# Gated results added to residual rows by the scatter, and output norm factors made in three groups

## The edit

There are two parts. In the experts, the gates of all (token, choice) pairs are written to a small HBM table. For each tile GpSimd gathers the 128 gates that its rows need (`gate_in`), ScalarE multiplies by them when it copies the third product out of PSUM, and the scatter adds the rows to `acc`, an HBM copy of the residual rows stored beforehand, with an add as the DMA's compute operation. Both rows of a token now go to the same row of `acc`. The load of `pair_out` and the sums on VectorE, ScalarE and GpSimd are removed; the output is copied from `acc`, HBM to HBM.

In the attention, the norm factors are made in three groups of chunks (8, 6 and 3), the first two inside the loop over the second part's chunks. The order in which the first part's squares are summed changes with it, three sums per chunk until chunk 11. The 20 transposes are split: 5, then two output products, 5 more, and the last 10 inside the pipeline over batches. The score and rank products use one PSUM bank each instead of two, and the output product's wait for the normed rows of an earlier batch becomes a wait for that batch's residual sum and statistics. The load of `w3` still waits for 15 transposes, which now end later.

```diff
+OUT_TURNS = {2: range(10, 15), 3: (15, 16), 4: (17, 18, 19)}
+GROUPS = ((0, NA, 0, 0), (NA, 6, 1, 0), (NA + 6, NB - 6, 1, 6))
+def sums_in(c):
+    if c < NA + 4:
+        return (c, 2 * (c - NA), 2 * (c - NA) + 1)
+    return (c,)
...
 # SyncE
+            sp.wait_ge(var_ready, 3 * B + 2)
+            by_row = acc[0:P * NTILE, :].rearrange("(p n) c -> p n c", n=NTILE)
+            sp.dma_start(by_row[:, 0:2 * B, :], h[:, 0:2 * B, :]).then_inc(acc_stored, 16)
...
+            sp.wait_ge(gate_ready, 1)
+            sp.dma_start(gates[0:TOPK * P * NTILE, :].rearrange("(p r) o -> p (r o)", p=P),
+                         gate[:, :, :].rearrange("p n k -> p (n k)")).then_inc(gates_stored, 16)
...
             for b in range(B):
-                sp.dma_start(got[:, TT * b:TT * (b + 1), :, :].rearrange("p n k c -> p n (k c)"),
-                             flat[at:at + TT * P, :].rearrange("(n p) c -> p n c", p=P)).then_inc(got_loaded[b], 16)
...
+                sp.dma_start(out[b, 1:T, :].rearrange("(t p) c -> p t c", p=P),
+                             by_row[:, 2 * b:2 * b + 2, :]).then_inc(stored, 16)
...
 # GpSimd
+            def gate_in(j):
+                last = 16 * j.n
+                if not isinstance(last, int) or last:
+                    apart(pool, gate_loaded, last)
+                apart(pool, pair_ready, j.n + 1)
+                nc.gpsimd.indirect_dma_start(
+                    out=gate_row[:, j.place:j.place + 1], out_offset=None, in_=gates,
+                    in_offset=bass.IndirectOffsetOnAxis(ap=gate_id[:, j.place:j.place + 1], axis=0)
+                    ).then_inc(gate_loaded, 16)
             def results_out(j):
...
                 nc.gpsimd.indirect_dma_start(
-                    out=pair_out, out_offset=bass.IndirectOffsetOnAxis(ap=pair_id[:, j.place:j.place + 1], axis=0),
-                    in_=ys[:, j.slot, :], in_offset=None).then_inc(ys_stored[j.slot], 16)
+                    out=acc, out_offset=bass.IndirectOffsetOnAxis(ap=acc_id[:, j.place:j.place + 1], axis=0),
+                    in_=ys[:, j.slot, :], in_offset=None, compute_op=ALU.add).then_inc(ys_stored[j.slot], 16)
...
 # ScalarE
-                nc.scalar.copy(ys[:, j.slot, :], ps[:, 6, 0:C]).then_inc(ys_ready, 1)
+                act.wait_ge(gate_loaded, 16 * j.n + 16)
+                nc.scalar.mul(ys[:, j.slot, :], ps[:, 6, 0:C], gate_row[:, j.place:j.place + 1]).then_inc(ys_ready, 1)
...
 # VectorE, in the loop over the second part's chunks
+                if c == NA + 3:
+                    means(0)
+                if c == NA + 4:
+                    factors(0)
+                if NA + 4 <= c < NA + 7:
+                    outputs_scaled(0, c - NA - 4)
+                if c == NA + 6:
+                    means(1)
+                if c == NA + 7:
+                    factors(1)
+                    outputs_scaled(1, 0)
+            means(2)
+            outputs_scaled(0, 3)
+            factors(2)
...
 # TensorE
-                ge(pe, x2_ready, b - 1)
+                if b >= 2:
+                    pe.wait_ge(var_ready, 2 * B + b)
...
+            for k in range(5):
+                turned_out(k)
             pe.wait_ge(wo_ready, 1)
             attn_out(0)
+            attn_out(1)
+            for k in range(5, 10):
+                turned_out(k)
             for b in range(B + 3):
-                if b < B:
+                if 1 <= b < B:
                     attn_out(b + 1)
                 if 1 <= b <= B + 1:
                     score(b - 1)
                 if b >= 2:
                     ranks(b - 2)
+                for k in OUT_TURNS.get(b, ()):
+                    turned_out(k)
```

More of the change, by code:

```diff
@@ L46, with turn_bank, sums_to @@
 EPS = 1e-6
+OUT_TURNS = {2: range(10, 15), 3: (15, 16), 4: (17, 18, 19)}
+def turn_bank(k):
+    return 6 + k % 2 if k < 10 else 5 + 2 * (k % 2)
+GROUPS = ((0, NA, 0, 0), (NA, 6, 1, 0), (NA + 6, NB - 6, 1, 6))
[3 more added lines that the diff above has]
+    return (c,)
+def sums_to(c):
+    return sum(len(sums_in(n)) for n in range(NA, c))
 class Steps:
@@ L120, in vit_block @@
         v_rows = nc.dram_tensor("v_rows", [G, HG, CH, TP], F32).ap()
-        pair_out = nc.dram_tensor("pair_out", [TOPK * (NTILE * P + 1), C], F32).ap()
+        acc = nc.dram_tensor("acc", [P * NTILE + P, C], F32).ap()
+        gates = nc.dram_tensor("gates", [TOPK * (P * NTILE + P), 1], F32).ap()
         ident = sb("ident", [P, P])
@@ L244, in vit_block @@
         hidT = cut(27140, [2, FF])
-        got = cut(0, [NTILE, TOPK, C])
         stats = sb("stats", [P, 2, 2, 6])
@@ L275, in vit_block @@
         zslot = sb("zslot", [P, E], I32)
-        gate = sb("gate", [P, TOPK, NTILE])
+        gate = sb("gate", [P, NTILE, TOPK])
         gexp = sb("gexp", [P, NTILE])
@@ L282, in vit_block @@
         other = sb("other", [P, 2])
-        pair_id = sb("pair_id", [P, 4], U32)
+        gate_id = sb("gate_id", [P, 4], U32)
+        acc_id = sb("acc_id", [P, 4], U32)
+        gate_row = sb("gate_row", [P, 4])
         etab_f = sb("etab_f", [P, NT])
@@ L416, in vit_block @@
         ys_stored = [sem(f"ys_stored{s}") for s in range(2)]
[L417 to L420, removed]
+        gate_ready = sem("gate_ready")
+        gates_stored = sem("gates_stored")
+        acc_stored = sem("acc_stored")
+        gate_loaded = sem("gate_loaded")
         stored = sem("stored")
@@ L623, in _ @@
                 sp.dma_start(w3[:, e, :, :], W3[e].rearrange("(a p) c -> p a c", p=P)).then_inc(ld_down, 16)
+            sp.wait_ge(var_ready, 3 * B + 2)
+            by_row = acc[0:P * NTILE, :].rearrange("(p n) c -> p n c", n=NTILE)
+            sp.dma_start(by_row[:, 0:2 * B, :], h[:, 0:2 * B, :]).then_inc(acc_stored, 16)
+            sp.dma_start(by_row[0:B, 2 * B, :], h[0:B, 2 * B, :]).then_inc(acc_stored, 16)
             sp.wait_ge(pool_const, 13)
+            sp.dma_start(acc[P * NTILE:, :], zero_rows[:, 0:C]).then_inc(acc_stored, 16)
+            sp.dma_start(gates[TOPK * P * NTILE:, :].rearrange("(p r) o -> p (r o)", p=P), zero_rows[:, 0:TOPK]).then_inc(gates_stored, 16)
             sp.wait_ge(zslot_ready, 1)
@@ L661, in _ @@
                 sp.wait_ge(ys_stored[s], 16 * (NT // 2))
-            flat = pair_out[:, :].rearrange("(t k) c -> t (k c)", k=TOPK)
             for b in range(B):
-                at = 1 + TT * P * b
-                sp.dma_start(got[:, TT * b:TT * (b + 1), :, :].rearrange("p n k c -> p n (k c)"),
-                             flat[at:at + TT * P, :].rearrange("(n p) c -> p n c", p=P)).then_inc(got_loaded[b], 16)
[L667 to L670, removed]
-                if b < B:
[L672 to L675, removed]
+                sp.dma_start(out[b, 1:T, :].rearrange("(t p) c -> p t c", p=P),
+                             by_row[:, 2 * b:2 * b + 2, :]).then_inc(stored, 16)
+            sp.dma_start(out[:, 0, :], by_row[0:B, 2 * B, :]).then_inc(stored, 16)
             sp.wait_ge(stored, 16 * (B + 1))
@@ L699, in _ @@
                            allow_small_or_imprecise_dtypes=True).then_inc(pool_const, 1)
-            st.link(nc.gpsimd.iota(token2[:, :], pattern=[[TOPK * P, NTILE]], base=TOPK, channel_multiplier=TOPK,
+            st.link(nc.gpsimd.iota(token2[:, :], pattern=[[TOPK, NTILE]], base=0, channel_multiplier=TOPK * NTILE,
                                    allow_small_or_imprecise_dtypes=True))
@@ L761, in _ @@
             st.link(nc.gpsimd.tensor_copy(x2[:, :, C], token2[:, :]))
-            nc.gpsimd.memset(zero_rows, 0.0).then_inc(pool_const, 1)
+            st.link(nc.gpsimd.memset(zero_rows, 0.0))
+            nc.gpsimd.iota(zero_rows[:, C:C + 1], pattern=[[0, 1]], base=TOPK * P * NTILE, channel_multiplier=TOPK,
+                           allow_small_or_imprecise_dtypes=True).then_inc(pool_const, 1)
             for b in range(B + 1):
@@ L771, in _ @@
                             in_=x2[0:rows, n, :], in_offset=None).then_inc(scattered, 16)
+            def gate_in(j):
[7 more added lines that the diff above has]
+                    ).then_inc(gate_loaded, 16)
             def results_out(j):
-                ge(pool, ys_stored[1 - j.slot], 16 * (j.half + j.slot))
+                last = 16 * (j.half + j.slot)
+                if not isinstance(last, int) or last:
+                    apart(pool, ys_stored[1 - j.slot], last)
                 apart(pool, ys_ready, j.n + 1)
                 nc.gpsimd.indirect_dma_start(
-                    out=pair_out, out_offset=bass.IndirectOffsetOnAxis(ap=pair_id[:, j.place:j.place + 1], axis=0),
-                    in_=ys[:, j.slot, :], in_offset=None).then_inc(ys_stored[j.slot], 16)
+                    out=acc, out_offset=bass.IndirectOffsetOnAxis(ap=acc_id[:, j.place:j.place + 1], axis=0),
+                    in_=ys[:, j.slot, :], in_offset=None, compute_op=ALU.add).then_inc(ys_stored[j.slot], 16)
+            pool.wait_ge(gates_stored, 32)
+            for n in range(3):
+                gate_in(tile(n))
+            pool.wait_ge(acc_stored, 48)
```

(105 more changed lines are left out.)

1 line of the change is left out of this document (removed).

## The program it belongs to

```python
# end of the attention: o is (heads, tokens, 16)
o = o * rsqrt(mean(o * o, axis=-1) + EPS) * o_norm_w
h = h + o.reshape(tokens, 256) @ Wo.T

# experts
x = layernorm(h)
scores = x @ Wg.T
topk_scores, topk_idx = top_k(scores, 2)
gates = softmax(topk_scores)
expert_out[e] = (silu(x @ W1[e].T) * (x @ W2[e].T)) @ W3[e].T
h = h + sum over the two chosen experts of gate * expert_out
```

## The kernel as it stood

| what | value |
|---|---|
| median of 3 timed runs | 771.09 us (766.21 to 772.65) |
| profiled execution | 771.45 us |
| its span in the trace | 769.7 us |
| TensorE matmul busy | 554.5 us, 72% |
| VectorE busy | 469.9 us, 61% |
| ScalarE busy | 305.1 us, 40% |
| GpSimd busy | 148.3 us, 19% |
| mean granted TensorE clock | 0.833 of full speed |

### One profiled run, no edit

One profiled execution on the slowest core, in us unless ns is written; L12 is line 12 of the kernel. 1 busy time (PEld: TensorE's weight loads), 2 busy tenths in 40 slices (PEclk: granted clock), 3 DMA queues, 4 the chain that ended last, 5 costly groups with the idle time before them and its releaser, 6 DMA issues.

```text
span 769.7 us, 16927 instructions
## 1 busy us (share of the span) xinstructions
PE 554.5 (72%) x6048; PEld 391.9 (51%) x6049; DVE 469.9 (61%) x1138; ACT 305.1 (40%) x670; POOL 148.3 (19%) x181
## 2 busy tenths in 40 slices
PE   2787888876895500676787587807999999999920
PEld 1565566654775400465666466603556556655510
DVE  1589899996947999961765747653344334334315
ACT  1125688886651402853744332101222332223213
POOL 2322221221030000000710003760111111111112
PEclk9798999998885755855699588658999999999975
DMA  4211002211169874014030693243555555555436
GB/s 132 53 46 43 27 31 70 74 43 45 44 141 230 239 175 109 4 34 95 7 113 6 223 370 106 102 135 82 152 163 150 147 154 162 148 146 158 130 123 227
DMA packets 107953, 89.24 MB, mean 116 GB/s; under 512 B 39232, under 2 KB 93032, under 8 KB 107504
## 3 DMA queue, kind: packets, MB, share of 16 engines
q1 hardware_dynamic: 74480, 72.50, 31.5%
q10 hardware_dynamic: 29888, 6.35, 4.6%
q0 software_dynamic: 3520, 9.49, 3.4%
HBM read 49.82 MB, written 33.88 MB: 109 GB/s over the span
## 4 chain that ended last, share of the span: by engine, by line
PE 49%; DVE 21%; ACT 8%; DMA 7%; issue 6%; ACTq 3%; POOL 2%; SPq 2%; DVEq 0%; POOLq 0%
PE ps L1996 16%; PE ps L2012 8%; PE ps L1693 4%; DVE arena L1290 3%; DVE arena L1208 3%; PE ps L1938 3%; PE ps L1894 3%; ACT arena L478 2%; PE ps L1662 2%; DVE arena L1160 2%; PE ps L1880 2%; ACTq L926 2%; PE ps L1671 2%; PE ps L1831 2%; PE ps L1711 2%
## 5 line engine op out<-in xcount | busy, mean ns | idle before, releaser
L1996 PE MATMUL ps<-arena 128*128 x320 | 145.5, 598 | 18.8 <-DVE arena L1588 18.8
L1996 PEld LDWEIGHTS ps<-arena 128*128 128x128 f32 x320 | 61.3, 192 | 80.4 <-issue 78.6
L1598 DVE TENSOR_TENSOR arena<-arena,ps 128x512 f32<-128x512 f32 x40 | 27.5, 688 | 112.4 <-PE ps L1996 105.7
L1065 ACT COPY arena<-arena 128x512 f32<-128x512 f32 x39 | 24.1, 618 | 138.8 <-DMA arena<-hid_rows 128.2
L2012 PE MATMUL ps<-arena 128*128 x320 | 75.9, 380 | 4.1 <-ACT arena L1075 2.1
L2012 PEld LDWEIGHTS ps<-arena 128*128 128x128 f32 x320 | 60.6, 190 | 29.4 <-issue 23.1
L777 POOL DMA_INDIRECT pair_out<-arena,pair_id x40 | 38.4, 960 | 186.8 <-ACT arena L1075 180.9
L1208 DVE SCALAR_TENSOR_TENSOR arena<-arena,taps 128x257 f32<-128x257 f32 x144 | 64.1, 517 | 8.1 <-ACT arena L825 8.0
L1693 PE MATMUL ps<-arena 128*128 128x257 f32 x192 | 52.1, 414 | 11.7 <-ACT arena L814 5.5
L1831 PE MATMUL ps<-arena 64*32 64x128 f32 (+1 forms) x1088 | 20.7, 281 | 50.4 <-DMA arena<-arena 44.3
L1693 PEld LDWEIGHTS ps<-arena 128*128 128x128 f32 x192 | 36.8, 201 | 24.2 <-ACT arena L825 10.3
(11 more groups left out here) (220 smaller groups left out, 1066.4 us busy)
## 6 DMA issues: line engine op xcount, KB each, us to landing
arena<-in_W SPq DMA_DIRECT2D x24, 512.0 KB, 9.1
hid_rows<-arena SPq DMA_DIRECT2D x39, 256.0 KB, 2.1
arena<-hid_rows SPq DMA_DIRECT2D x156, 64.0 KB, 2.2
arena<-expert_in ACTq DMA_DIRECT2D x160, 32.0 KB, 2.2
arena<-pair_out SPq DMA_DIRECT2D x8, 512.0 KB, 8.5
gram<-arena SPq DMA_DIRECT2D x16, 144.0 KB, 4.5
arena<-gram SPq DMA_DIRECT2D x4, 576.0 KB, 10.3
arena<-arena SPq DMA_DIRECT2D x16, 144.0 KB
```

The lines of the kernel that those rows point to most:

```text
L1598: V.tensor_tensor(o, a, b, ALU.mult).then_inc(hid_ready, 1)
L1996: last = mm(ps[:, bank + j.slot, :], xsT[:, j.slot, c * P:(c + 1) * P], w[:, ds(e, 1), c, :].rearrange("p o f -> p (o f)"), start=(c == 0) ...
```

## Measured

The kernel now needs 2.9% less time.

The changed kernel takes 748.97 us (median of 4 runs, 744.13 to 752.37) against 771.87 us: a ratio of 0.9714, 95% interval 0.9642 to 0.9786; the medians differ by 22.9 us. The profiled execution took 748.77 us and spans 747.0 us; the mean granted TensorE clock is 0.847.

A forecast was written before the change was run, and what follows sets the result against it. TensorE was taken to pace the steady expert tiles at 5.16 us and to fill most of the attention's pipeline. 771 - 4.5 (norm groups) - 4 (split transposes) + 3 (last scatters) - 12 (end) = 753.5, said 754 us, range 740 to 775.

The forecast's parts named there:

- the end of the kernel: Behind the last result scatter's landing: HBM copies of 2 MB, about 14 us, replace a 26.2 us stretch; 12 us go.
- the adding scatter: Expert stage: 1 us more from one scatter to the next, 4.9 us, hidden under TensorE's 5.16 us; 3 us more at the end.
- The attention part: Norm groups and split transposes together: 8.5 us less, with the pipeline behind them taken as already mostly TensorE.
- The norm factors: End of the attention: with three groups only 3 chunks of 17 stay behind the loop, 2.5 us for 7.0; 4.5 us go.
- The split transposes: Behind the norm: output products start some 12 us earlier, 4 us of it kept; single banks may take some back.
- The strongest way to slower: Expert stage: scatter takes 2 us more, 5.9 us, paces 38 tiles: 30 us, 787 us; slower by over 1% given 0.12.

## Looking back

### Why the prediction was right, and where its reasons were off

The prediction said 754 us in a range of 740 to 775; measured are 749.0 us. The direction and every term's sign held; one of the reasons was wrong, and three terms were mis-sized in ways that partly cancel: the attention and the end of the kernel gave more than forecast, the adding scatter cost more. That the sum is only 5 us off owes something to this.

The cause of the gain is in two places of about equal worth. With the attention's part of the change alone the kernel took 759.6 us, 12.3 us less than before; with the experts' part alone 761.2 us, 11.6 us less; with both 749.0 us, 22.9 us less.

**The attention part: the wrong step was what sets the pace.** The prediction took the pipeline over the batches behind the output norm to be "already mostly TensorE" and so kept only 4 us of the 12 us by which the first output products come earlier, 8.5 us for the whole part; alone it gave 12.3 us. It isn't TensorE's work that ends this stage. GpSimd's 34 token scatters do, one each 1.26 us, and they have little to wait for between the first and the last, before and after: 43.4 and 44.5 us. The slots of the last batch, the rows to which its tokens go, were written 12 us before the last scatter landed in the kernel before and 15 us in the changed one. An extra memset of 0.31 us behind each scatter made the stretch from the first slots to the last landing 9.6 us longer, with all work of TensorE and VectorE unchanged. What counts is therefore how soon the first batch reaches its slots, and most of what is gained ahead of them goes to the end, less what the row's few waits take up. Counted from the start of the loop over the second part's chunks, the first slots came 17.6 us earlier and the last scatter landed 16.5 us earlier. Of the 17.6 us, 6.8 lie ahead of the first transpose, 8.0 between it and the first output product, which now has 5 transposes ahead of it and not 20, and 2.8 behind that. The trace of before had this: GpSimd waited 24.5 us for the first slots and about 2 us for all others. It holds as long as the pipeline makes slots as fast as GpSimd uses them up; in the kernel before the two were about level, 5.3 us a batch and 5.06 us for its four scatters.

**The norm factors: right mechanism, and the size by the mean of the traces.** The prediction gave 4.5 us to making them in three groups. The first transpose moved 6.8 us nearer to the loop's start (46.5 to 39.6 us); with one group again it moved back by 5.4 us, the last scatter landed 8.0 us later, and the kernel took 753.7 us, 4.7 us more by the medians, in intervals that overlap. A part of the 6.8 us is TensorE's clock, granted at 0.50 near the loop's end (424 to 428 us) before and at 1.00 after, its levels of 1.2 and 2.4 GHz. Over all eight traces the first transpose stands at 45.0 to 46.5 us with the factors made at once and at 39.6 to 42.6 us with three groups, 4.5 us apart by the means.

**The split transposes: the size can't be settled.** With all 20 ahead of the products the slots came 7.5 us later and the kernel took 751.0 us, 2 us more, in intervals that overlap. The last scatter landed 5.2 us later than in the changed kernel's trace, but only 0.7 us later than in another trace with the same split. What the loosened wait and the single banks do was not tried apart. Taken back one at a time, the groups and the split account for 4.7 and 2 of the attention part's 12.3 us; where the rest comes from stays open.

**The end of the kernel: mis-sized.** The prediction put 14 us for the copies from HBM to HBM, after the 14.8 us that issue and load of the result pairs took, and so 12 us of gain. The copies took 10.7 us from the first issue to the end, in place of 26.1 us for load, sums and store: 15.4 us. Half the bytes are read, and nothing has to be computed and stored behind them; which of the two saves more was not tried.

**The adding scatter: right in the steady stage, too small at its ends.** The prediction allowed 1 us more from one scatter to the next, 4.9 us, which just hides under TensorE's 5.16 us a tile, and 3 us at the end. The tile stays at 3.43 + 1.73 = 5.16 us. The strongest way to slower, a scatter that takes 2 us more and paces the tiles, didn't come. To landing the adding scatter takes 4.3 us where the plain one took 3.0, and the issue on GpSimd 1.58 us where it was 0.96. At the end of the stage, where the landing releases the next scatter, two stand 4.02 us apart, and 2.82 us with the add left out (the rows then replace one another and nothing is summed): the add costs 1.2 us there, near the 1 us allowed. What the prediction left out is that the add also lengthens other transfers: the store of the hidden rows lands in 2.9 us in place of 2.1, and at the first tiles and at the last, where its round trip isn't covered, that shows. With the add left out the store is back at 2.0 us, and the stretch from the last token scatter's landing to the first transfer behind the last result scatter takes 226.2 us, as before the change (226.3). Five traces with the add need 229.0 to 233.8 us, some 5 us more by the means, where 3 were allowed.

The Trainium skill, page "DMA: Bandwidth & Descriptors", section "Rules for kernel authors", says that an accumulating DMA reads its destination and writes it later, and that another access of the same bytes has to wait for its semaphore. The longer landing, 4.3 against 3.0 us, agrees with the extra read; the kernel kept one scatter behind the other, and no run here had two adding scatters in flight.

### What to carry to other kernels

When a pipeline over several engines is tuned, look for the engine whose instructions follow one another without waits once they have begun: if it runs through from its first item to the last, what is left to gain is an earlier start or less time per item. A busy share over the whole span doesn't show it: GpSimd was at 19% there before the change and still set a stage's end. Within the stage it was busy for 33.1 of 44 us (472 to 516 us), TensorE for 24.9.
A sum that sits alone at the end of a kernel can go into the scatter's add, if the slower scatter still fits under the steady pace of the tiles; its price is then paid at the first and last tiles and by other transfers, and a run with the add left out shows it.

### What the runs showed of the hardware

- The add in a scatter of 128 rows of 1 KB costs on both sides: GpSimd's issue is 1.58 us in place of 0.96, the landing 4.3 us in place of 3.0. The mean busy share of the DMA engines in the steady stage (560 to 700 us) went from 0.53 to 0.68 at the same 153 GB/s, and back to 0.53 without the add; the gather of 128 gates a tile, 40 in all, adds nothing that can be seen there.
- The granted TensorE clock in the pipeline behind the norm, the same operations in another order. Windows of the kernel before (stretch, its us, busy us of PE, PEld, DVE, ACT and POOL, granted clock, DMA share, GB/s):

```profile
430.00:440.00 10.00, 0.63 (x5) 0.60 (x4) 7.32 (x9) 2.84 (x6) 0.00 (x0) 0.67 0.91 326
...
464.00:476.00 12.00, 10.10 (x45) 7.98 (x46) 7.55 (x50) 2.10 (x6) 3.19 (x4) 0.72 0.19 62
```

and of the changed kernel:

```profile
428.00:435.00 7.00, 1.41 (x70) 1.13 (x68) 6.76 (x17) 2.21 (x6) 0.00 (x0) 0.86 0.66 215
...
446.00:458.00 12.00, 9.61 (x63) 7.70 (x64) 9.47 (x59) 4.51 (x15) 1.18 (x1) 1.00 0.60 222
```

  At 1.00, the level of 2.4 GHz, TensorE did 63 matmuls in 12 us; at 0.72, partly at 1.2 GHz, 45 in the same time and about as busy; the mix of products in the two windows isn't quite the same. Ahead of it TensorE had next to nothing to do for 10 us before the change, and for 7 us after it. No run here changed the clock alone. One pair comes near it: the kernel without the add has the changed kernel's attention code, its granted clock from 456 to 476 us was 0.83 against 1.00, GpSimd waited 6.1 us against 3.4 for the slots of later batches, and the last token scatter landed 4.5 us later, counted from the loop. What part of the earlier slots is the clock's doing stays open.
